# The last image's left stores without a limit of two in flight

## Chip, cores and metric

One Trainium2 chip; the program runs on 8 of its cores, each with its own 4 of the 32 images. The metric is the device time of the slowest core in microseconds.

## The reference

x has the shape (32, 512, 64, 64) in fp32. Its 512 channels are split into a left and a right half of 256. The rest of the reference file (norm helpers) is not used.

```python
xl, xr = jnp.split(x, 2, axis=1)
g = jnp.mean(xl, axis=(2, 3)).reshape(N, 1, Ch)
q = jax.nn.sigmoid(_conv1d(g, w_q, b_q))[:, 0, :]          # 5 taps along the channels
qk = q[:, :, None] * q[:, None, :]
qk = jax.nn.softmax(qk.reshape(N, Ch * Ch), axis=-1).reshape(N, Ch, Ch)
value = xl.transpose(0, 2, 3, 1).reshape(N, H * W, Ch)
att = jnp.einsum('npc,ncd->ndp', value, qk).reshape(N, Ch, H, W)
x1 = xl * att
gl = jnp.mean(xr, axis=(2, 3)).reshape(N, 1, Ch)
al = jax.nn.sigmoid(_conv1d(gl, w_loc, b_loc)).reshape(N, Ch, 1, 1)
x2 = xr * al + xr
return jnp.concatenate([x1, x2], axis=1) + x
```

## The kernel before

A core holds N = 4 images. An image is four tiles of 128 channels by HW = 4096 positions: two left tiles (T = 2) and two right ones. Three of the four images fit into SBUF at a time (`SLOTS = 3`), in the tensor `img`; an image is computed in place and stored from there. Each input and output byte crosses the DMA engines once: 33.55 MB in, 33.55 MB out.

The engines work as follows. ScalarE sums each half (L232) and computes the gate values. TensorE computes the attention of the left half in G = 8 groups of GC = 512 positions (`attention`, L384). DVE adds one to each group's result and multiplies it with the image in place (`product`, L306); each product counts up `left_done`. DVE also scales the two right tiles (`right_half`, L321), which counts up `right_done`. For the last image the right half is scaled after the fifth group, before the sixth.

All loads and stores are issued by SP, in one fixed order, on one queue, and each has its own semaphore. `store_left(n)` stores both left tiles of an image in pieces: two pieces of 2.1 MB for the first three images, four of 1.05 MB (two groups each) for the last one. `store_right(n)` stores one tile at a time: two pieces of 1.05 MB a tile for the first image, one of 2.1 MB for the others. Before a piece, SP waits until its data is computed (L167, L174).

`keep_step` is a limit on stores in flight. It keeps a list of the stores that went through it, and before a new one it waits until the last but one of the list has landed (L162). Two kinds of stores go through it: the right pieces of the first image, and the left pieces of the last image. The first image is the one whose slot is loaded again, with the last image (L196 to L202); that is the turn of the change's name. For the last image SP issues the right stores first and then the left ones; after that it waits for all stores (L205).

Of the kernel before, what the change touches and what calls it, by code (L numbers as in the profile page):

```python
# [19 lines left out]
def gated_channel_kernel(nc: bass.Bass, x: bass.AP, conv: bass.AP, out: bass.AP, channels: int):  # L20
# [6 lines left out]
    N, P, ROW = x.shape  # L27
# [30 lines left out]
    def left_pieces(n):  # L58

        step = (2 if n == N - 1 else 4) * GC  # L60
        return [(lo, lo + step) for lo in range(0, HW, step)]

    def right_pieces(n):

        step = SUM if n + SLOTS < N else HW
        return [(lo, lo + step) for lo in range(0, HW, step)]

    def load_pieces(n, side):

        return [(0, HW)]  # L70
# [8 lines left out]
    with ctx:  # L79
# [69 lines left out]
        @block.sync  # L149
        def _(sp):  # L150
            def load(n, side, tiles=range(T)):
                for t in tiles:
                    tile = FIRST_TILE[side] + t
                    for (lo, hi), done in zip(load_pieces(n, side), loaded[n, side, t]):
                        sp.dma_start(img[:, n % SLOTS, tile, lo:hi], x_t[n, tile, :, lo:hi]).then_inc(done, 16)  # L155

            in_flight = []

            def keep_step(stored):

                if len(in_flight) >= 2:
                    sp.wait_ge(in_flight[-2], 16)  # L162
                in_flight.append(stored)

            def store_left(n):
                for (lo, hi), stored in zip(left_pieces(n), left_stored[n]):
                    sp.wait_ge(left_done, n * G + hi // GC)  # L167
                    if n == N - 1:
                        keep_step(stored)
                    sp.dma_start(out_p[n, :, 0:T, lo:hi], img[:, n % SLOTS, 0:T, lo:hi]).then_inc(stored, 16)  # L170

            def store_right(n):
                for t in range(T):
                    sp.wait_ge(right_done, n * T + t + 1)  # L174
                    for (lo, hi), stored in zip(right_pieces(n), right_stored[n][t]):
                        if n + SLOTS < N:
                            keep_step(stored)
                        sp.dma_start(out_t[n, T + t, :, lo:hi],
                                     img[:, n % SLOTS, T + t, lo:hi]).then_inc(stored, 16)


            for n, side in HALVES[:2 * SLOTS]:
                if (n, side) == (SLOTS - 1, "left"):
                    sp.wait_ge(band_step, 2 * K)
                load(n, side)

            for n in range(N):
                if n == N - 1:
                    store_right(n)
                    store_left(n)  # L190
                    continue
                store_left(n)
                store_right(n)
                if n + SLOTS < N:

                    *landed, last = left_stored[n] + sum(right_stored[n], [])  # L196
                    for stored in landed:
                        sp.wait_ge(stored, 16)
                    load(n + SLOTS, "left")
                    load(n + SLOTS, "right", range(T - 1))  # L200
                    sp.wait_ge(last, 16)
                    load(n + SLOTS, "right", range(T - 1, T))  # L202
            for n in range(N):
                for stored in left_stored[n] + sum(right_stored[n], []):
                    sp.wait_ge(stored, 16)  # L205
# [236 lines left out]
```

## Time and profile before

| | us |
|---|---|
| median of 2 runs | 203.63 (203.24 to 204.03) |
| the profiled execution | 204.19 |
| its span on the slowest core (core 2) | 202.5 |
| spans of the other cores | 199.2 to 201.5 |
| TensorE busy on core 2 | 153.1 (76%) |
| DVE busy | 72.4 (36%) |
| ScalarE busy | 73.0 (36%) |
| DMA over the span | 331 GB/s, 96.8% of 16 engines' time |

The span runs from the first to the last instruction of a core. The execution's own time is 1.7 us longer, for what lies around the instructions. Busy shares are means over the whole span; each stage has its own limit, and the slices by time show which.

### The profile page before, as it was taken

To read this page: it belongs to the slowest core of one execution; us is meant where nothing else is said; L and a number is where in the kernel's file an instruction comes from. 1 tells how busy PE (TensorE), PEld (TensorE's weight loads), DVE (VectorE), ACT (ScalarE), POOL (GpSimd) and SP (SyncE) were. 2 spreads that over 40 slices of the span, in tenths; PEclk is the share of its full clock that TensorE was granted. 3 is DMA by queue.
4 is the path that set the end of the run, shared out by engine and by line. 5 is a ranking of instruction groups with operands and counts; after the bars stand their busy time and mean duration, and the time that the engine had idled before them with its cause. 6 is when DMAs were issued, how large, how long until landed. Compare 5 with 4: busy or idle time off the path is not lost.

```text
span 202.5 us, 1224 instructions; the slowest of 8 cores (199.2 to 202.5 us)
## 1 busy us (share of the span) xinstructions
PE 153.1 (76%) x354; PEld 73.1 (36%) x354; DVE 72.4 (36%) x82; ACT 73.0 (36%) x89; POOL 4.9 (2%) x11
## 2 busy tenths in 40 slices
PE   1002439999999999999999999999999999900000
PEld 0000433444644454464445444544544454300000
DVE  5920010423223228731332583223329558220000
ACT  0077389762200079953003999300096000000000
POOL 8100000000000000000000000000000000000000
PEclk9999999988888888888888888888888888875555
DMA  5999999999999999999979999999999999999996
GB/s 165 282 298 333 333 337 353 340 346 343 325 351 353 340 337 395 369 351 338 293 196 311 298 304 346 390 385 367 346 356 341 348 356 349 359 349 359 346 336 245
DMA packets 6472, 67.18 MB, mean 332 GB/s; under 512 B 578, under 2 KB 578, under 8 KB 1602
## 3 DMA queue, kind: packets, MB, share of 16 engines
q1 hardware_dynamic: 6464, 67.11, 96.8%
q8 instruction: 3, 0.05, 0.1%
q14 instruction: 3, 0.02, 0.0%
q10 hardware_dynamic: 2, 0.00, 0.0%
HBM read 33.55 MB, written 33.55 MB: 331 GB/s over the span
## 4 chain that ended last, share of the span: by engine, by line
PE 75%; DMA 8%; ACT 2%; issue 2%; DVE 1%; SPq 0%; DVEq 0%; ACTq 0%
PE att L384 67%; DMA img<-x 8%; PE z_left L353 2%; PE z_left L358 2%; PE z_right L374 2%; ACT sum_junk L232 1%; PE z_left L366 1%; DVE img L306 1%; ACT prob L244 0%; DVE prob L299 0%; ACT tanh_q L239 0%; SPq L155 0%; DVE left_rep L287 0%; DVE half_q L292 0%; DVE inv_total L297 0%
## 5 line engine op out<-in xcount | busy, mean ns | idle before, releaser
L384 PE MATMUL att<-img,prob 128*128 128x512 f32 x256 | 137.9, 705 | 1.0 <-DVE prob L299 1.0
L384 PEld LDWEIGHTS att<-img,prob 128*128 128x128 f32 x256 | 56.2, 224 | 72.2 <-issue 72.2
L306 DVE SCALAR_TENSOR_TENSOR img<-att,img 128x1024 f32<-128x1024 f32 x32 | 39.2, 1224 | 79.7 <-PE att L384 79.7
L232 ACT ACTIVATE sum_junk<-img 128x2048 bf16<-128x2048 f32 x32 | 61.1, 1909 | 6.3 <-DMA img<-x 4.1
L250 ACT ACTIVATE gain<-z_right,half_bias 128x2 f32<-128x2 f32 x4 | 1.0, 262 | 58.0 <-PE z_right L374 58.0
L353 PE MATMUL z_left<-band_q,left_rep 128*128 128x256 f32 x16 | 6.3, 508 | 18.5 <-DVE left_rep L287 18.4
L321 DVE TENSOR_SCALAR img<-img,gain 128x4096 f32<-128x4096 f32 x8 | 18.5, 2350 | 0.4
L353 PEld LDWEIGHTS z_left<-band_q,left_rep 128*128 128x128 f32 x16 | 3.6, 244 | 21.7 <-issue 21.5
L239 ACT ACTIVATE tanh_q<-z_left,half_bias 128x258 f32<-128x258 f32 x4 | 1.9, 477 | 15.2 <-PE z_left L358 15.2
L287 DVE TENSOR_SCALAR left_rep<-ones,left_sum 128x128 f32<-128x128 f32 x8 | 2.6, 342 | 13.0 <-ACT sum_junk L232 13.0
L232 ACT ACTIVATION_READ_ACCUMULATOR sum_junk<-img 128x1 f32 x32 | 6.0, 187 | 0.0
L358 PEld LDWEIGHTS z_left<-left_rep,band_q 128*128 128x128 f32 x32 | 5.7, 251 | 0.4
L374 PEld LDWEIGHTS z_right<-right_tot,band_loc 128*128 128x128 f32 x32 | 5.0, 223 | 2.4 <-issue 2.4
L232 ACT ACT_TABLE_LOAD x1 | 1.3, 1283 | 11.3 <-DMA img<-x 11.3
L244 ACT ACTIVATE prob<-tanh_q,half_q 128x256 f32<-128x256 f32 x8 | 4.7, 592 | 1.5 <-DVE half_q L292 1.5
L358 PE MATMUL z_left<-left_rep,band_q 128*128 128x1 f32 x32 | 5.0, 279 | 0.0
L366 PEld LDWEIGHTS z_left<-row_sum,ones 128*128 128x128 f32 x16 | 3.1, 247 | 4.2 <-issue 4.2
L366 PE MATMUL z_left<-row_sum,ones 128*128 128x1 f32 x16 | 2.7, 273 | 2.4 <-ACT prob L244 2.4
L374 PE MATMUL z_right<-right_tot,band_loc 128*128 128x1 f32 x32 | 4.4, 260 | 0.0
L280 DVE SCALAR_TENSOR_TENSOR band_q<-img,taps,band_q 128x512 f32<-128x512 bf16 x5 | 4.1, 829 | 0.0
L280 DVE SCALAR_TENSOR_TENSOR band_loc<-img,taps,band_loc 128x512 f32<-128x512 bf16 x5 | 4.1, 812 | 0.0
L292 DVE TENSOR_SCALAR half_q<-tanh_q 128x2 f32<-128x2 f32 x4 | 0.7, 170 | 7.9 <-ACT tanh_q L239 7.9
(18 smaller groups left out, 13.3 us busy)
## 6 DMA issues: line engine op xcount, KB each, us to landing
img<-x SPq DMA_DIRECT2D x16, 2048.0 KB, 30.6
out<-img SPq DMA_DIRECT2D x12, 2048.0 KB, 27.9
out<-img SPq DMA_DIRECT2D x8, 1024.0 KB, 10.7
taps_row<-conv ACTq DMA_DIRECT2D x1, 0.0 KB
```

The source lines that it names most:

```text
L232: nc.scalar.activation(sum_junk[:, :], img[:, n % SLOTS, FIRST_TILE[side] + t, s * SUM:(s + 1) * SUM], ACT.Copy, accum_out=into[:, t, s:s ...
L239: nc.scalar.activation(tanh_q[:, :], z_left[:, 0:CH + T], ACT.Tanh, bias=half_bias[:, 0:1], scale=0.5 / HW).then_inc(tanh_q_ready, 1)
L244: nc.scalar.activation(prob[:, n % 2, t, :], tanh_q[:, 0:CH], ACT.Exp, bias=half_q[:, t:t + 1], scale=half_q[:, t:t + 1], accum_out=row_su ...
L280: nc.vector.scalar_tensor_tensor(band[:, :, :], diag[:, k], taps[:, i, k:k + 1], band[:, :, :], ALU.mult, ALU.add).then_inc(band_step, 1)
L287: nc.vector.tensor_scalar(left_rep[:, t, :], ones[:, :], left_sum[:, t, 0:1], left_sum[:, t, 1:2], ALU.mult, ALU.add).then_inc(left_rep_re ...
L306: nc.vector.scalar_tensor_tensor(xl, att[:, (n * G + g) % GBUF], 1.0, xl, ALU.add, ALU.mult)\
L321: nc.vector.tensor_scalar(xr, xr, gain[:, t:t + 1], None, ALU.mult).then_inc(right_done, 1)
L353: nc.tensor.matmul(z_left[:, 0:CH], left_rep[:, c, :], band_q[:, c, :], start=(c == 0), stop=(c == T - 1))
L358: z_mm = nc.tensor.matmul(z_left[:, CH + d:CH + d + 1], band_q[:, c, d * P:(d + 1) * P], left_rep[:, c, 0:1], start=(c == 0), stop=(c == T ...
L366: total_mm = nc.tensor.matmul(z_left[:, TOTAL:TOTAL + 1], ones[:, :], row_sum[:, c:c + 1], start=(c == 0), stop=(c == T - 1))
L374: z_mm = nc.tensor.matmul(z_right[:, d:d + 1], band_loc[:, c, d * P:(d + 1) * P], right_tot[:, c:c + 1], start=(c == 0), stop=(c == T - 1))
L384: att_mm = nc.tensor.matmul(att[:, group % GBUF, d, :], prob[:, n % 2, c, d * P:(d + 1) * P], img[:, n % SLOTS, c, g * GC:(g + 1) * GC], s ...
```

## The change

The wait of `keep_step` is taken off the left stores of the last image, so that each is issued when its two groups are done. The right stores of the first image keep it.

```diff
@@ -165,8 +165,6 @@
             def store_left(n):
                 for (lo, hi), stored in zip(left_pieces(n), left_stored[n]):
                     sp.wait_ge(left_done, n * G + hi // GC)
-                    if n == N - 1:
-                        keep_step(stored)
                     sp.dma_start(out_p[n, :, 0:T, lo:hi], img[:, n % SLOTS, 0:T, lo:hi]).then_inc(stored, 16)
```

## Rows read from the trace of the kernel before

**Rows 1.** Page, part 2: busy tenths and DMA rate in 40 slices

```profile
PE   1002439999999999999999999999999999900000
DMA  5999999999999999999979999999999999999996
GB/s 165 282 298 333 333 337 353 340 346 343 325 351 353 340 337 395 369 351 338 293 196 311 298 304 346 390 385 367 346 356 341 348 356 349 359 349 359 346 336 245
```

**Rows 2.** Chain of waits, its end: start us, us, what

```profile
164.89 12.75 PE att L384 x24
177.73 1.23 DVE img L306
```

**Rows 3.** Waits of SP from 165 us on: total us, times, longest

```profile
SPq L162 <- DMA out<-img: 24.7, 2, 22.4
SPq L205 <- DMA out<-img: 3.5, 2, 2.8
```

**Rows 4.** Product of the sixth group of the last image

```profile
170.16 1.22 DVE L306 SCALAR_TENSOR_TENSOR img<-att,img 128x1024 f32<-128x1024 f32 x1
```

**Rows 5.** Last five stores, four answers: duration, starts; issue to landing

```profile
L178 SPq DMA_DIRECT2D out<-img x1: 332/332/332, 170.3 to 170.3; - x1
DMA to landing us min/median/max: 20.9/20.9/20.9
...
L170 SPq DMA_DIRECT2D out<-img x2: 383/388/392, 170.8 to 171.3; - x2
DMA to landing us min/median/max: 23.4/24.5/25.6
...
L170 SPq DMA_DIRECT2D out<-img x1: 372/372/372, 194.3 to 194.3; - x1
DMA to landing us min/median/max: 5.0/5.0/5.0
...
L170 SPq DMA_DIRECT2D out<-img x1: 373/373/373, 197.0 to 197.0; - x1
DMA to landing us min/median/max: 5.1/5.1/5.1
```

**Rows 6.** Earlier stores, issued from 119.9 to 123.5 us, same columns

```profile
L178 SPq DMA_DIRECT2D out<-img x1: 345/345/345, 119.9 to 119.9; - x1
L170 SPq DMA_DIRECT2D out<-img x1: 383/383/383, 123.5 to 123.5; - x1
DMA to landing us min/median/max: 35.0/36.3/37.5
```

**Rows 7.** Stages; last two columns are DMA share and GB/s

```profile
165.00:188.00 23.00, 12.62 (x24) 4.97 (x23) 8.64 (x7) 0.25 (x1) 0.00 (x0) 0.72 1.01 355
194.00:202.50 8.50, 0.00 (x0) 0.00 (x0) 0.00 (x0) 0.00 (x0) 0.00 (x0) 0.50 0.74 285
198.00:200.00 2.00, 0.00 (x0) 0.00 (x0) 0.00 (x0) 0.00 (x0) 0.00 (x0) 0.50 1.01 401
```

**Rows 8.** The same in steps of 0.5 us, core 2

```profile
194.00:194.50 0.50, 0.00 (x0) 0.00 (x0) 0.00 (x0) 0.00 (x0) 0.00 (x0) 0.50 0.85 279
194.50:195.00 0.50, 0.00 (x0) 0.00 (x0) 0.00 (x0) 0.00 (x0) 0.00 (x0) 0.50 0.48 156
195.00:195.50 0.50, 0.00 (x0) 0.00 (x0) 0.00 (x0) 0.00 (x0) 0.00 (x0) 0.50 0.90 360
200.50:201.00 0.50, 0.00 (x0) 0.00 (x0) 0.00 (x0) 0.00 (x0) 0.00 (x0) 0.50 0.29 115
201.00:201.50 0.50, 0.00 (x0) 0.00 (x0) 0.00 (x0) 0.00 (x0) 0.00 (x0) 0.50 0.12 49
```

**Rows 9.** The same dip on cores 0 and 4, two answers

```profile
190.00:192.00 2.00, 0.00 (x0) 0.00 (x0) 0.00 (x0) 0.00 (x0) 0.00 (x0) 0.50 0.65 256
...
192.00:194.00 2.00, 0.00 (x0) 0.00 (x0) 0.00 (x0) 0.00 (x0) 0.00 (x0) 0.50 0.68 268
```

## The prediction

> **What bounds the kernel now.** I read the page's slices first [rows 1]. TensorE and DVE work up to the 36th of 40 slices, while the 16 DMA engines are at nine tenths or more in every slice but the first, one in the middle and the last, at 330 to 360 GB/s. The reader is to see there that the last four slices hold DMA work alone. The chain of waits says the same from the other side: it ends with the last group of the last image, 177.73 + 1.23 = 178.96 us [rows 2], and the span is 202.5 us. So for 23.5 us nothing computes and the stores drain. What ends last is the DMA backlog, not an engine.
>
> Then the queue of SP. From 165 us on it waits 24.7 us at L162, the line of the limit, 22.4 us of it once [rows 3]. That is a large wait, and it is the one that the change takes out. Whether it costs anything is read from what the DMA engines do meanwhile, and that is the main view here. From 165 to 188 us their share is 1.01 at 355 GB/s [rows 7]: SP stands still and the engines are full. The wait lies beside a backlog of right and left stores that were issued earlier.
>
> The landings give that backlog its size. Call the four left stores of the last image p0 to p3, each 128 x 2 x 1024 x 4 B = 1.05 MB. p0 is issued at 170.8 us and lands 23.4 us later, at 194.2; p1 lands at 171.3 + 25.6 = 196.9; p2 is issued at 194.3, when p0 has landed, and lands at 199.3; p3 is issued at 197.0 and lands at 202.1 [rows 5]. Only p2 and p3 are held back.
>
> **The change part by part.** (1) It removes four waits at L162 from SP. The first two were for stores that landed long ago (the limit's list holds the right stores of the first image at that point), so p0 and p1 go out as before. p2 is then held by its data alone. Its sixth group is done at 170.16 + 1.22 = 171.4 us [rows 4], so it goes out at once behind p1, at about 171.7 instead of 194.3. p3's data is done at 179.0 [rows 2], so it goes out then instead of at 197.0. Behind these waits on SP there is nothing but the final waits at L205, of which 3.5 us are left before [rows 3]; they become about 23 us, for the same landings. No engine waits for these stores, and nothing is loaded into their slots. The waits themselves and their instructions are thus worth nothing.
>
> (2) What can be won is DMA time that stood idle because the queue held too little. That shows in one place: in the three half microseconds from 194.0 the shares are 0.85, 0.48 and 0.90, that is 0.15 + 0.52 + 0.10 = 0.77 of 0.5 us, or 0.39 us of all 16 engines [rows 8]. The other cores have the same dip behind their own p0: 0.35 of 2 us, 0.7 us, on core 0 and 0.32 of 2 us, 0.64 us, on core 4 [rows 9]. Core 2 is the core that sets the time, so its 0.39 us counts first. The dip means that half of the engines had finished both p0 and p1 while the slowest one had just finished p0.
>
> (3) What that is worth at the end I bound in three ways. By bytes: from 194.0 us to the end 8.5 us x 285 GB/s = 2.42 MB are moved [rows 7], and the last of them between 201.0 and 201.5 us, since the share there is 0.12 [rows 8]; say 201.3. At the rate of the full queue, 355 GB/s, the same bytes take 6.8 us and end at 200.8: 0.5 us less. At the best rate of the tail, 401 GB/s [rows 7], they take 6.0 us and end at 200.0: 1.3 us less. Both assume that all 16 engines end together, and they don't: before, the tail from 200.5 on is 0.71 + 0.88 = 1.59 of 0.5 us of idle engines, 0.8 us [rows 8].
>
> By the slowest engine: a store has landed when its last engine is done, so the distance of landings is the pace of the slowest. p0 to p1 is 2.7 us, p1 to p2 2.4 us, p2 to p3 2.8 us [rows 5]. If the slowest engine had run dry between p1 and p2, that gap would be the longest; it is the shortest. So the engine that ends last was never short of work: p2 was issued 2.6 us before p1 landed. The dip was idle time of engines that were ahead. With the change they go on with p2 and p3, run ahead to the end and stand idle there instead, and the slowest gets less room than it had in the dip. With three gaps of 2.7 us after p0, p3 lands at 202.3, 0.2 us later than now; with three of 2.4 us at 201.4, 0.7 us earlier.
>
> So between 1.3 us won and some tenths lost. I take 0.2 us won, about half of core 2's dip: nearest to the landings' rows, which show the end itself, and a little towards the byte count, because bandwidth that fast engines use earlier is free for the slow ones later.
>
> The Trainium skill (DMA: Bandwidth & Descriptors, Anatomy of one DMA) puts one DMA at about 2.0 us fixed, most of it the receipt for the last byte, plus the bytes at 436 GB/s; an estimate from it is 4.4 us for a store of 1.05 MB, and the rows have 5.0 and 5.1. Taken for each store held back it would promise up to 2 x 2.0 us; two stores in flight hide it, as the landings 2.4 to 2.8 us apart show, and the sum does not use it.
>
> (4) A deeper queue is the only thing added. After p3 the backlog holds one or two more stores than now. Stores issued from 119.9 us on took 35.0 to 37.5 us to land [rows 6], a deeper backlog than this one, at full share, and their issue took SP the same 0.35 to 0.38 us. So I see no price of depth on SP. The order in the queue is unchanged: right, right, p0, p1, p2, p3.
>
> **The rivals.** *A: nearly nothing (my forecast).* The span goes down by 0.2 us, from 0.7 less to 0.2 more by the gaps of the landings. *B: the whole idle time comes back, and at the best rate.* For it: the shares above are really lost, on every core. Against it: the landings are not late after the dip. It gives 1.3 us less, 202.3 us. *C: slower, because the full queue runs at a lower rate than the thin one.* Place: the last three stores. With the limit, the three landings after p0 take 202.1 - 194.2 = 7.9 us, 2.6 us each, 398 GB/s; with the full queue from 165 to 188 us the rate is 355 GB/s, 2.95 us for each store [rows 5, 7]. If a full queue is what holds the rate at 355, three stores take 8.9 us after p0, p3 lands at 203.1 and the kernel takes 1.0 us more, 204.6 us. It decides if the gaps after p0 stay at 2.95 us to the end. Against it: p0 to p1, both issued with the full queue, is already at 2.7 us, and the faster rate may come from other cores that have less to do then, which the change leaves alone. The Trainium skill (HBM Reference, Specifications) gives about 358 GB/s per core where two cores share a memory; by that figure, as an estimate, three stores take 8.8 us, which is this rival's result. The row of 355 agrees with it and that of 401 does not. *D: the change does nothing to the issue times.* Excluded for p2 and p3 by the waits [rows 3]; it would give 203.6.
>
> A gain above 2%, 4.1 us, has no place: all the idle share from 194.0 to the end is 0.26 x 8.5 = 2.2 us [rows 7], receipts included. A loss of that size would need each of the last three stores to take twice its time.
>
> **How the numbers follow.** The profiled execution took 204.19 us, 1.7 us around a span of 202.5; less 0.2 us it is 204.0. The median of the two runs is 203.63, which becomes 203.4. Chances: A 0.80, B 0.07, C 0.10, D and anything unseen 0.03. The two runs lie 0.8 us apart, as wide as most of these effects. A's bounds are 202.9 and 203.8. With that scatter of a median on them, and going out to within 0.1 us of B's 202.3 and C's 204.6, the range is 202.4 to 204.5. About 2% is what a measurement of this kernel can tell from no change; every case lies within it, so faster and slower get 0.02 each for what I don't see.
>
> **What the changed kernel's profile would show.** L162 has no waits late in the kernel, p2 is issued at about 171.7 and p3 at 179.0 us, and L205 waits some 23 us. Issue to landing of p2 and p3 is about 27 and 23 us instead of 5. The dip behind p0's landing is gone, in every core, and the tail of idle engines at the end is longer than the present 0.8 us: that decides between A and B. p3 lands 0 to 0.5 us earlier. If the dip goes and the end moves by 0.7 us or more, B is right; if the landings after p0 stand 2.95 us apart, C. I would be wrong by more than the range if the depth of the queue mattered for something outside the tail, for example if the other cores' stores delayed one core much more than now.

## The result, and the profile after

The changed kernel takes 204.06 us (median of 25 runs, 203.61 to 204.9), the kernel before 203.65 us beside it (24 runs, 202.87 to 204.27). The ratio is 1.0022, with a 95% interval of 1.0013 to 1.0032: 0.26 to 0.65 us slower. The forecast was 0.2 us faster.

The profiled execution took 204.66 us, with a span of 203.0 us on core 2. TensorE and DMA in its 40 slices, as in [rows 1]:

```profile
PE   1002559999999999999995117999999992000000
DMA  6999999999999999998879999999999999999995
GB/s 210 310 284 333 326 336 333 345 345 347 360 333 345 339 339 394 374 350 303 307 211 313 287 316 326 395 374 366 349 350 337 345 362 355 358 344 352 328 359 195
```

In this execution TensorE of core 2 has a higher granted clock, 1.00 from 50 to 85 us and again from 160 to 170.4 us, where it was 0.81 before. It ran ahead of the loads and stands for three slices in the middle until the last image is there; that image came no later than before, its first two tiles landed at 111.3 and 118.4 us (before 111.9 and 119.3). TensorE was done with it at 170.3 us, some 9 us earlier than before, and the end did not move with it. That confirms the reading of [rows 1, 2]: what ends last is the stores, whatever the engines do.

SP's waits from 160 us on, as in [rows 3]:

```profile
SPq L203 <- DMA out<-img: 25.7, 5, 15.2
SPq L172 <- DVE img L319: 9.5, 2, 7.6
```

The wait of the limit is gone, and the final waits (now L203) have grown from 3.5 to 25.7 us. p0, p1 and p3 of core 2 (duration of the issue in ns, its start, then us from issue to landing), as in [rows 5]:

```profile
L168 SPq DMA_DIRECT2D out<-img x1: 421/421/421, 164.4 to 164.4; - x1
DMA to landing us min/median/max: 29.9/29.9/29.9
...
L168 SPq DMA_DIRECT2D out<-img x1: 452/452/452, 164.9 to 164.9; - x1
DMA to landing us min/median/max: 32.6/32.6/32.6
...
L168 SPq DMA_DIRECT2D out<-img x1: 5294/5294/5294, 170.4 to 170.4; - x1
DMA to landing us min/median/max: 32.3/32.3/32.3
```

p0 lands at 194.3, p1 at 197.5, p3 at 202.7 us; before it was 194.2, 196.9 and 202.1. From p0 to p3 that is 8.4 us instead of 7.9. Over the 8 cores the mean of this distance is 8.44 us against 8.30 before. One execution is too little to read an effect of this size from landings: before, the single cores lie between 7.9 and 9.2 us. The DMA share is a clearer view. Core 2 of the changed kernel in steps of 0.5 us, last two columns share and GB/s, after p0's landing and at the end, as in [rows 8]:

```profile
194.00:194.50 0.50, 0.00 (x0) 0.00 (x0) 0.00 (x0) 0.00 (x0) 0.00 (x0) 0.50 0.99 360
194.50:195.00 0.50, 0.00 (x0) 0.00 (x0) 0.00 (x0) 0.00 (x0) 0.00 (x0) 0.50 1.06 385
195.00:195.50 0.50, 0.00 (x0) 0.00 (x0) 0.00 (x0) 0.00 (x0) 0.00 (x0) 0.50 1.05 393
...
199.50:200.00 0.50, 0.00 (x0) 0.00 (x0) 0.00 (x0) 0.00 (x0) 0.00 (x0) 0.50 0.84 344
200.00:200.50 0.50, 0.00 (x0) 0.00 (x0) 0.00 (x0) 0.00 (x0) 0.00 (x0) 0.50 0.58 238
200.50:201.00 0.50, 0.00 (x0) 0.00 (x0) 0.00 (x0) 0.00 (x0) 0.00 (x0) 0.50 0.35 139
201.00:201.50 0.50, 0.00 (x0) 0.00 (x0) 0.00 (x0) 0.00 (x0) 0.00 (x0) 0.50 0.16 66
201.50:202.00 0.50, 0.00 (x0) 0.00 (x0) 0.00 (x0) 0.00 (x0) 0.00 (x0) 0.50 0.08 33
202.00:202.50 0.50, 0.00 (x0) 0.00 (x0) 0.00 (x0) 0.00 (x0) 0.00 (x0) 0.50 0.02 8
```

The dip to 0.48 is gone. In its place the end has become ragged: before, the share fell from full to 0.29 within one step and was over in two [rows 8]; now it takes six steps to run out. To compare kernels I read two numbers for each of the 8 cores from such rows. The *tail* is the idle share, times 0.5 us, summed over the last six half microseconds, of which the last one is the last with a share above 0.01. The *dip* is the same sum over the 8 us ahead of those. A share above 1 counts as no idle time. Means over 8 cores: dip 0.49 us before and 0.06 after, tail 0.90 us before and 1.54 after. So idle time went from the middle, and more came at the end.

### The profile page after: what moved, and what is told of

Its sections match the earlier page's. It is cut to its first block, busy times and chain, and to the rows that moved or that the text cites. A ratio compares the mean times of both kernels' runs of the same rounds, so it can differ in the third digit from the quotient of the medians.

```text
span 203.0 us, 1220 instructions; the slowest of 8 cores (199.6 to 203.0 us)
## 1 busy us (share of the span) xinstructions
PE 132.8 (65%) x354; PEld 65.8 (32%) x354; DVE 72.1 (36%) x82; ACT 72.9 (36%) x89; POOL 4.9 (2%) x11
## 4 chain that ended last, share of the span: by engine, by line
PE 44%; DMA 30%; ACT 4%; DVE 3%; issue 3%; SPq 0%; DVEq 0%; ACTq 0%
PE att L382 38%; DMA img<-x 16%; DMA out<-img 14%; ACT sum_junk L230 3%; PE z_left L356 2%; PE z_left L351 2%; DVE img L319 1%; PE z_right L372 1%; PE z_left L364 1%; DVE img L304 1%; ACT prob L242 0%; SPq L155 0%; DVE left_rep L285 0%; DVE prob L297 0%; ACT tanh_q L237 0%
## 5 line engine op out<-in xcount | busy, mean ns | idle before, releaser
L382 PE MATMUL att<-img,prob 128*128 128x512 f32 x256 | 117.4, 616 | 1.0 <-DVE prob L297 1.0
L382 PEld LDWEIGHTS att<-img,prob 128*128 128x128 f32 x256 | 49.7, 198 | 60.0 <-issue 60.0
L351 PE MATMUL z_left<-band_q,left_rep 128*128 128x256 f32 x16 | 6.8, 540 | 30.1 <-DVE left_rep L285 30.1
L372 PEld LDWEIGHTS z_right<-right_tot,band_loc 128*128 128x128 f32 x32 | 4.2, 192 | 1.9 <-issue 1.9
L372 PE MATMUL z_right<-right_tot,band_loc 128*128 128x1 f32 x32 | 3.8, 240 | 0.0
```

What stands on the lines that cost most here:

```text
L351: nc.tensor.matmul(z_left[:, 0:CH], left_rep[:, c, :], band_q[:, c, :], start=(c == 0), stop=(c == T - 1))
L372: z_mm = nc.tensor.matmul(z_right[:, d:d + 1], band_loc[:, c, d * P:(d + 1) * P], right_tot[:, c:c + 1], start=(c == 0), stop=(c == T - 1))
L382: att_mm = nc.tensor.matmul(att[:, group % GBUF, d, :], prob[:, n % 2, c, d * P:(d + 1) * P], img[:, n % SLOTS, c, g * GC:(g + 1) * GC], s ...
```

## The experiments

All stand on the changed kernel unless said otherwise. Two theories were at stake. *Levelling*: the 16 engines drift apart by up to the time of a store; a queue that runs short stops the ones ahead, and the others catch up; without it they stay apart until the end. *Thin queue*: few stores in flight are served faster (398 against 355 GB/s in the trace of before), so any limit on depth pays.

**One wait put back, the first: p2_waits_p0**

```diff
                     sp.wait_ge(left_done, n * G + hi // GC)
+                    if n == N - 1 and lo == 4 * GC:
+                        sp.wait_ge(left_stored[n][0], 16)
```

> One of the limit's two waits put back: p2 waits until p0 has landed (about 194.2 us); p3 is issued right behind p2, about 194.7 us, so that three stores are in flight from there on, as in the changed kernel. Levelling theory (the 16 engines are up to one store apart; a queue that runs short stops the ones ahead for half a microsecond and the ones behind catch up; without it the same idle time stands at the very end): the dip after p0's landing is back, and the time is that of the kernel before, 203.65, ratio 0.999 to 1.001. Thin-queue theory (few stores in flight are served faster, 398 against 355 GB/s): the queue is as full as in the changed kernel over the last three stores, ratio to before 1.002. Third view, nothing but scatter between kernels' instruction streams: no order between the runs.

Measured: ratio to before 1.0007 (0.9982 to 1.0032), 205.67 us on a chip where the kernel before took 205.66. Core 2, from p0's landing on:

```profile
194.50:195.00 0.50, 0.00 (x0) 0.00 (x0) 0.00 (x0) 0.00 (x0) 0.00 (x0) 0.50 0.42 164
195.00:195.50 0.50, 0.00 (x0) 0.00 (x0) 0.00 (x0) 0.00 (x0) 0.00 (x0) 0.50 0.20 82
195.50:196.00 0.50, 0.00 (x0) 0.00 (x0) 0.00 (x0) 0.00 (x0) 0.00 (x0) 0.50 0.99 401
...
200.50:201.00 0.50, 0.00 (x0) 0.00 (x0) 0.00 (x0) 0.00 (x0) 0.00 (x0) 0.50 0.77 238
201.00:201.50 0.50, 0.00 (x0) 0.00 (x0) 0.00 (x0) 0.00 (x0) 0.00 (x0) 0.50 0.26 90
201.50:202.00 0.50, 0.00 (x0) 0.00 (x0) 0.00 (x0) 0.00 (x0) 0.00 (x0) 0.50 0.12 49
```

The dip is back and the end is short again: dip 0.53, tail 1.05 us. The queue is as full behind the dip as in the changed kernel, with p1, p2 and p3 in it. The interval holds the forecasts of both theories, 1.000 and 1.002; the second measurement below (at most 1.0008) leaves only the first.

**The other wait alone: p3_waits_p1**

```diff
+                    if n == N - 1 and lo == 6 * GC:
+                        sp.wait_ge(left_stored[n][1], 16)
```

> The other wait alone: p2 is free at about 171.7 us, p3 waits until p1 has landed (about 197 us). Levelling theory: the dip moves to about 197.5 us, before the last store, its engines end closest together, ratio to before 0.998 to 1.000. Thin-queue theory: only the last store is in a thin queue, it gains half of what the limit gains, ratio about 1.001.

Measured: 1.0003 (0.9979 to 1.0027), dip 0.63, tail 1.12 us. The interval holds both forecasts, and the expected closest end did not come: the tail is no shorter than in p2_waits_p0.

**A limit of three: p3_waits_p0**

```diff
+                    if n == N - 1 and lo == 6 * GC:
+                        sp.wait_ge(left_stored[n][0], 16)
```

> A limit of three: p3 waits until p0 has landed. p1 and p2 are then still queued, about 5.7 us of work, more than the 2.3 us by which the engines are apart, so no engine runs dry. Levelling theory: no dip, time of the changed kernel, ratio to before 1.002. Thin-queue theory: the queue is thinner than in the changed kernel before p0 lands plus and equal after, ratio 1.001 to 1.002. If a free p3 of itself costs (its early issue beside the last work of the other engines), the ratio is 1.000.

Measured: 1.0032 (1.0004 to 1.0059), so the early issue of p3 by itself, which would have given 1.000, is not what costs. There is a wait, but it comes while two stores are still queued; nothing runs dry (dip 0.07) and the tail is 1.43 us. Core 0 at the end:

```profile
201.00:201.50 0.50, 0.00 (x0) 0.00 (x0) 0.00 (x0) 0.00 (x0) 0.00 (x0) 0.50 0.58 238
201.50:202.00 0.50, 0.00 (x0) 0.00 (x0) 0.00 (x0) 0.00 (x0) 0.00 (x0) 0.50 0.40 164
202.00:202.50 0.50, 0.00 (x0) 0.00 (x0) 0.00 (x0) 0.00 (x0) 0.00 (x0) 0.50 0.26 107
202.50:203.00 0.50, 0.00 (x0) 0.00 (x0) 0.00 (x0) 0.00 (x0) 0.00 (x0) 0.50 0.10 41
203.00:203.50 0.50, 0.00 (x0) 0.00 (x0) 0.00 (x0) 0.00 (x0) 0.00 (x0) 0.50 0.06 25
```

**The dip earlier: early_level**

```diff
-        step = SUM if n + SLOTS < N else HW
+        step = SUM if n + SLOTS < N or n == N - 1 else HW
...
+                    if n == N - 1 and lo == 0:
+                        sp.wait_ge(right_stored[n][T - 1][0], 16)
```

> The changed kernel with one wait earlier: the last image's right tiles are stored in two pieces each of 1.05 MB, and p0 waits until the last but one of these pieces has landed (about 188 us); p1, p2 and p3 are free behind it. Levelling theory: a dip at about 188.5 us levels the engines, four stores follow in which they drift apart again, so a part of the loss comes back: ratio to before 1.000 to 1.0015. Thin-queue theory: the last stores are served from a full queue, and the early dip gives nothing: ratio 1.002 or more.

Measured: 1.0016 (0.9996 to 1.0037). Core 2 has its dip at 190 to 191 us, with four stores behind it:

```profile
190.00:190.50 0.50, 0.00 (x0) 0.00 (x0) 0.00 (x0) 0.00 (x0) 0.00 (x0) 0.50 0.65 213
190.50:191.00 0.50, 0.00 (x0) 0.00 (x0) 0.00 (x0) 0.00 (x0) 0.00 (x0) 0.50 0.54 205
191.00:191.50 0.50, 0.00 (x0) 0.00 (x0) 0.00 (x0) 0.00 (x0) 0.00 (x0) 0.50 1.03 401
```

The ratio lies just above the range of levelling, and its interval holds both forecasts. The tail is 1.30 us, as long as in the kernels without a dip (1.29 to 1.54): four stores behind the dip, little of it is left.

**The changed kernel again: after_again**

> The changed kernel unaltered, on the same chip as the next three. Ratio to before 1.001 to 1.003 under every theory; its tail of idle engines, over the last 3 us of each core's stores, is about 1.5 us against 0.9 us before.

Measured: 1.0014 (1.0001 to 1.0028), dip 0.07, tail 1.29 us, less than the expected 1.5. Slower than before in a second measurement too.

**A limit of one: limit_one**

```diff
+                    if n == N - 1 and lo >= 4 * GC:
+                        sp.wait_ge(left_stored[n][lo // (2 * GC) - 1], 16)
```

> A limit of one: p2 waits until p1 has landed, p3 until p2 has. Levelling theory: the engines are level but all idle twice for the time between a landing and the first bytes of the next store, about 5.0 us from issue to landing against 2.7 us from landing to landing, so 2 x 2.3 us of idle time, of which the burst behind it gives something back: ratio to before 1.010 to 1.022. Thin-queue theory (fewer in flight is served faster): the shorter queue keeps the rate near or above 398 GB/s, ratio 1.000 to 1.005.

Measured: 1.0145 (1.0124 to 1.0166), 206.97 us (four runs; the others have twelve). Core 4, where all engines are empty for a microsecond and more, twice, and where the end is the most level of all:

```profile
195.00:195.50 0.50, 0.00 (x0) 0.00 (x0) 0.00 (x0) 0.00 (x0) 0.00 (x0) 0.50 0.04 16
195.50:196.00 0.50, 0.00 (x0) 0.00 (x0) 0.00 (x0) 0.00 (x0) 0.00 (x0) 0.50 0.00 0
196.00:196.50 0.50, 0.00 (x0) 0.00 (x0) 0.00 (x0) 0.00 (x0) 0.00 (x0) 0.50 0.00 0
196.50:197.00 0.50, 0.00 (x0) 0.00 (x0) 0.00 (x0) 0.00 (x0) 0.00 (x0) 0.50 0.61 246
...
203.00:203.50 0.50, 0.00 (x0) 0.00 (x0) 0.00 (x0) 0.00 (x0) 0.00 (x0) 0.50 0.96 369
203.50:204.00 0.50, 0.00 (x0) 0.00 (x0) 0.00 (x0) 0.00 (x0) 0.00 (x0) 0.50 0.47 172
```

Dip 4.25, tail 0.56 us. The thin queue's forecast, 1.000 to 1.005, is excluded. The run also shows the price of a store that has the queue to itself, p2 and p3 of the same core:

```profile
L170 SPq DMA_DIRECT2D out<-img x1: 372/372/372, 195.8 to 195.8; - x1
DMA to landing us min/median/max: 4.3/4.3/4.3
...
L170 SPq DMA_DIRECT2D out<-img x1: 372/372/372, 200.2 to 200.2; - x1
DMA to landing us min/median/max: 4.4/4.4/4.4
```

**The limit of two over six more microseconds: limit_from_right**

```diff
-        step = SUM if n + SLOTS < N else HW
+        step = SUM if n + SLOTS < N or n == N - 1 else HW
...
+                    if n == N - 1:
+                        keep_step(stored)
...
-                        if n + SLOTS < N:
+                        if n + SLOTS < N or n == N - 1:
                             keep_step(stored)
```

> The limit of two over all of the last image's stores: its right tiles in four pieces of 1.05 MB, each of them and p0 to p3 waits until the last but one has landed, so that from about 182 us on never more than two stores are in flight. Thin-queue theory: some 6 stores instead of 3 go at 398 instead of 355 GB/s, 3 x 0.3 us less than before: ratio 0.995. Levelling theory: a dip or unevenness behind each landing, the tail at the end as before, since the last dip alone counts: ratio 0.999 to 1.003, tail 0.9 us.

Measured: 1.0018 (1.0002 to 1.0035), where a thin queue would have given 0.995. One dip in about every 3 us, as on core 1:

```profile
188.00:188.50 0.50, 0.00 (x0) 0.00 (x0) 0.00 (x0) 0.00 (x0) 0.00 (x0) 0.50 0.37 139
191.00:191.50 0.50, 0.00 (x0) 0.00 (x0) 0.00 (x0) 0.00 (x0) 0.00 (x0) 0.50 0.59 221
194.00:194.50 0.50, 0.00 (x0) 0.00 (x0) 0.00 (x0) 0.00 (x0) 0.00 (x0) 0.50 0.58 180
197.00:197.50 0.50, 0.00 (x0) 0.00 (x0) 0.00 (x0) 0.00 (x0) 0.00 (x0) 0.50 0.57 213
```

The tail is 1.10 us. More dips than one do not pay, and this kernel is slower than before in spite of its last dip: it is the exception among the kernels here, as its dip (0.49 us) is that of the kernel before and its ratio that of the changed kernel. Levelling has room for that, but would not have said it: its range reached from 0.999 to 1.003. What its other dips cost was not measured apart.

**One store of 4.2 MB: one_store**

```diff
-        step = (2 if n == N - 1 else 4) * GC
+        step = (8 if n == N - 1 else 4) * GC
```

> The last image's left half in one store of 4.2 MB, issued when its eighth group is done (about 179 us), while the right stores still fill the queue until about 191 us. No wait, no landing, no boundary between stores in the last 20 us. Levelling theory: no dip, the tail of the changed kernel or longer, ratio to before 1.002 to 1.004. If the changed kernel's loss came from the number or the order of its four queued stores, or from their early issue, this one has neither and its ratio is 1.000.

Measured: 1.0029 (1.0015 to 1.0043). So a queue without any wait has the loss with a single late store too, without many queued stores or an early issue, unless the larger packets of this store cost as much by themselves, which was not tested. Its rows of 0.5 us jump, with the packets, far below and above a share of 1, so its dip and tail are not compared.

**Three again on another chip, and a smaller last store.** p2_waits_p0_b, p3_waits_p0_b and p3_waits_p1_b have the edits of their namesakes.

> The first kernel of the first set again, now to be read against p3_waits_p0_b alone: both free one of the limit's two waits, and only this one lets the queue run short. Levelling theory: ratio to before 0.999 to 1.001, tail of idle engines in the last 3 us near 1.0 us on the mean of 8 cores. Scatter between kernels: no order among the three that are run again.

> The limit of three again. Levelling theory: ratio to before 1.0015 to 1.003, no idle time before the tail, tail 1.3 to 1.5 us. Scatter: within 0.001 of p2_waits_p0_b.

> The wait ahead of p3 alone again. Levelling theory: ratio to before 0.999 to 1.001, tail near 1.1 us. Thin-queue theory has been left with nothing but the last stores; it too expects at most 1.001 here.

Measured: 0.9991 (0.9974 to 1.0008), 1.0013 (0.9997 to 1.0029) and 1.0004 (0.9987 to 1.0021); tails 1.23, 1.48 and 0.78 us. The tail of the first is longer than expected and that of the third shorter; the order of the ratios holds.

small_last stands on the kernel before:

```diff
-        step = (2 if n == N - 1 else 4) * GC
+        if n == N - 1:
+            return [(a * GC, b * GC) for a, b in ((0, 3), (3, 5), (5, 7), (7, 8))]
+        step = 4 * GC
```

> The kernel before, limit of two, but the last image's left stores hold 3, 2, 2 and 1 groups instead of 2 each: less lies behind the last levelling (1.57 instead of 2.1 MB). Levelling theory: the tail shortens by a tenth or two of a microsecond, ratio 0.999 to 1.0005. If what counts is how long a store takes from issue to landing: the last one, of 0.52 MB, is short, ratio 0.997.

Measured: 1.0003 (0.9987 to 1.002), tail 0.93 us. The tail did not shorten as expected: no gain from less work behind the dip, and none from a short last store. No kernel was found that beats the one before.

The runs side by side; dip and tail are means of 8 cores in one profiled execution:

| kernel | queue runs short | ratio to before | dip us | tail us |
|---|---|---|---|---|
| before | yes | 1 | 0.49 | 0.90 |
| p2_waits_p0, again | yes | 1.0007, 0.9991 | 0.53, 0.38 | 1.05, 1.23 |
| p3_waits_p1, again | yes | 1.0003, 1.0004 | 0.63, 0.77 | 1.12, 0.78 |
| small_last | yes | 1.0003 | 0.55 | 0.93 |
| early_level | yes, four stores earlier | 1.0016 | ahead of the 8 us | 1.30 |
| changed, again | no | 1.0022, 1.0014 | 0.06, 0.07 | 1.54, 1.29 |
| p3_waits_p0, again | no | 1.0032, 1.0013 | 0.07, 0.07 | 1.43, 1.48 |
| one_store | no | 1.0029 | | |
| limit_from_right | yes, four times and more | 1.0018 | 0.49 | 1.10 |
| limit_one | empty twice | 1.0145 | 4.25 | 0.56 |

The four runs that put back one wait before which the queue runs short have a mean ratio of 1.0001, the four without such a dip (changed and p3_waits_p0, twice each) 1.0020. In both kinds p3 waits in one kernel and is free in the other; what parts them is whether the queue ran short. p2_waits_p0 and p3_waits_p0 were measured side by side twice: 205.67 against 206.0 and 203.8 against 204.3 us, 0.3 and 0.5 us apart, with the shorter tail on the faster one each time. No single interval of these parts them fully (each of the two pairs of intervals overlaps); what speaks for the order is that it holds in all eight measurements of these kernels. Their tails keep it too, but closely: 0.78 to 1.23 us with a dip, 1.29 to 1.54 without.

## Why the prediction was wrong, point by point

*That the stores bound the end, and that SP's 24.7 us of waiting cost nothing:* right. The wait went from L162 to the final line and the time moved by 0.4 us. One reading beside it was too narrow: the slices of [rows 1] between the first and the last do not all stand at 330 to 360 GB/s but go from 282 to 395, the one in the middle 196; no sum used it.

*(1), the issue times:* right. On core 0 p3 went out at 177.9 us; on core 2 its data was ready earlier in this execution and it went out at 170.4.

*(2), the dip as the only place where anything could be won:* right as to the place. It is gone, 0.49 to 0.06 us on the mean.

*(3), the worth of the dip: here it failed.* The text had the right mechanism in its hands: engines that are ahead "run ahead to the end and stand idle there instead, and the slowest gets less room than it had in the dip". The tail grew from 0.90 to 1.54 us as it says, and in the second execution to 1.29. But the term that was put into the sum, 0.2 us won, "a little towards the byte count, because bandwidth that fast engines use earlier is free" for the others later, has the wrong sign. The measured term is 0.4 us lost (0.26 to 0.65), outside the bounds of 0.7 won to 0.2 lost that the gaps of the landings gave. That 204.06 us still lies in the stated range of 202.4 to 204.5 is no merit of this step: the range was drawn out by the scatter of two runs and towards rival C. What the runs show in its place: 0.43 us of idle time went from the middle and 0.64 us came at the end. Idle time in the middle is partly made up for. In limit_one the dip grew by 4.25 - 0.49 = 3.8 us and the time by 206.97 - 204.06 = 2.9 us (204.06 is here the kernel before on that chip), with the tail 0.3 us shorter. What makes up for it is seen in the rate at a full share. Core 2 from 195.5 to 200 us, before, changed and p2_waits_p0:

```profile
195.50:200.00 4.50, 0.00 (x0) 0.00 (x0) 0.00 (x0) 0.00 (x0) 0.00 (x0) 0.50 0.99 387
...
195.50:200.00 4.50, 0.00 (x0) 0.00 (x0) 0.00 (x0) 0.00 (x0) 0.00 (x0) 0.50 1.00 351
...
195.50:200.00 4.50, 0.00 (x0) 0.00 (x0) 0.00 (x0) 0.00 (x0) 0.00 (x0) 0.50 1.03 392
```

The engines of this core are as busy each time and move a tenth more behind a dip, with three stores in flight as with two. Taken over 8 cores and the 3.5 us ahead of the tail, GB/s divided by the share is 371 before, 361 to 380 in the four runs with one wait put back, and 337 to 352 in the four without a dip (366 in limit_from_right, which is slow all the same). The byte count used the 401 GB/s of [rows 7] as a rate that the changed kernel could have too; without the dip it did not come, although the other cores end then as before. At the end there is nothing left that could make up for anything. The byte count treated both kinds of idle time alike, and it should have had no weight in the choice.

*(4), the depth of the queue without a price on SP:* wrong, but without effect on the time. On cores 2 and 3 of the changed kernel the issue of p3 took 5.3 and 6.0 us instead of 0.4. Only the final waits were behind it. The stores of [rows 6], with a backlog longer in time, had shown nothing of the kind, but they had only five and six transfers in flight, against seven here. The price stood elsewhere in the same trace: of the loads of core 2 before, the last two were issued with nine in flight and took 4.3 and 5.7 us to issue:

```profile
L155 SPq DMA_DIRECT2D img<-x x1: 4275/4275/4275, 13.9 to 13.9; - x1
...
L155 SPq DMA_DIRECT2D img<-x x1: 5657/5657/5657, 18.2 to 18.2; - x1
```

*Rival B*, all of the idle time back: refuted, the sign was the other one. *Rival C*, the full queue runs slower: its sign came true, and its mark did not. Its mark was gaps of 2.95 us after p0; they are 8.44 / 3 = 2.8 us. It was right that the rate stays low without the limit, 351 GB/s on core 2, but wrong in what holds it there: three stores in flight behind a dip (p2_waits_p0) run at 392 GB/s and cost nothing, and two in flight over the whole drain (limit_from_right) gain nothing. It is the pause that goes with the higher rate, not the depth. The figure of about 358 GB/s per core (the Trainium skill, HBM Reference, Specifications) fits the rate with the queue full, 353 GB/s in the changed kernel from 160 to 188 us; the 387 and 392 GB/s behind a dip lie above it. *Rival D* is excluded by the issue times.

*The estimate of 4.4 us for a store by itself* (the Trainium skill, DMA: Bandwidth & Descriptors, Anatomy of one DMA) comes from a formula that the page gives for transfers issued by GpSimd; the stores here are issued by SP. The first rows here in which a store of 1.05 MB has the queue to itself, in limit_one, have 4.3 and 4.4 us. The trace agrees, and limit_one shows when the fixed part is really paid in this kernel: only with nothing else in flight.

Shown: the loss comes when the last stores have no dip close ahead of them, whatever the depth of the queue or the time of issue, and it goes when either wait puts the dip back. limit_from_right is the exception, with a dip and a loss of 1.0018. With the dip go two things, a shorter tail and a higher rate at a full share; how much of the 0.4 us each of them carries was not separated. That engines drift apart and are levelled by the dip is inferred from shares averaged over 16 engines: it was not shown which of them are behind, nor why.

It stays open why the rate is higher behind a dip. That the other core of a pair makes room while its partner pauses is not enough for it. Cores 2 and 3 from 195 to 196 us, before and then changed:

```profile
195.00:196.00 1.00, 0.00 (x0) 0.00 (x0) 0.00 (x0) 0.00 (x0) 0.00 (x0) 0.50 0.96 381
195.00:196.00 1.00, 0.00 (x0) 0.00 (x0) 0.00 (x0) 0.00 (x0) 0.00 (x0) 0.50 1.02 397
...
195.00:196.00 1.00, 0.00 (x0) 0.00 (x0) 0.00 (x0) 0.00 (x0) 0.00 (x0) 0.50 0.99 356
195.00:196.00 1.00, 0.00 (x0) 0.00 (x0) 0.00 (x0) 0.00 (x0) 0.00 (x0) 0.50 1.04 369
```

In this microsecond no core pauses: all eight have a share of 0.96 or more in both kernels, and they move 383 GB/s each on the mean before and 361 in the changed kernel. Each core's time is counted from its own start. A run with one core of each pair idle would tell what the partner does, and it was not made.

## What to carry to other kernels

A wait that is long in the queue's own view may cost nothing, and may even help: ask what the DMA engines do meanwhile, and what they do at the very end. Before the last stores of this kernel it paid slightly, 0.2%, to let the queue run short once, with about one store still in flight; a limit of three did not do it, a limit of one cost 1.4%, and several such places were no better than none. An effect of this size needs repeated runs of both kernels side by side to be seen at all. Idle time in the middle and at the end do not have the same price, so a sum of idle shares is no measure of what can be won, and a rate seen behind a pause is no measure of what the kernel runs at without the pause.

## What was not expected of the hardware

The DMA engines of a core do not end together: with the queue full, the last 3 us of a core's stores had idle time worth 1.3 to 1.5 us of all engines. After a pause of all engines (limit_one, core 4) the rate stood at 401 GB/s for 2 us, against 353 to 356 in the changed kernel with the queue full.

And an issue on SP, which mostly takes 0.33 to 0.5 us, can take several microseconds. On cores 2 and 3 of the changed kernel p3 took 5.3 and 6.0 us with seven stores issued and not landed, and two earlier stores of core 2, issued at 106.0 and 110.9 us, took 4.9 and 6.1; in p3_waits_p1 the last stores took up to 1.8 us. With five or six in flight, on core 0 of the changed kernel, it took 0.37 and 0.45 us. Neither the bytes nor the number alone decides: before, core 2 issued a store in 0.38 us with six transfers of 2.1 MB in flight (12.6 MB), while the 5.3 us came with four of 2.1 and three of 1.05 MB (11.5 MB); and a load with seven others in flight took 0.49 us at 12.6 us, the two of 4.3 and 5.7 us had nine. Whether it is the number of separate runs of memory that fills the queue was not tested.
